# A token stage re-ordered, weight splitting by way of PSUM, and unread products on TensorE around a stage change

## The chip, the cores and the metric

The kernel runs on one core of one Trainium2 chip. The metric is the device time of one execution in microseconds (us), the median of the runs. PE is TensorE, ACT ScalarE, DVE VectorE, POOL GpSimd, SP SyncE. A *q* behind an engine's name (SPq, ACTq) is its queue, from which transfers are issued.

## The reference, cut to what matters

```
x = x + tanh(g_xattn) * attention(layernorm(x), ctx, ctx)      # 64 sequences of 64 rows, 16 heads of 16, causal
x = x + tanh(g_ffn)   * experts(layernorm(x))

experts(h):                                                    # 4096 tokens of 256 values
    probs = softmax(h @ gate_w)                                # 32 experts
    w, sel = top_k(probs, 8);  w = w / sum(w)
    # each expert takes at most 2048 of its tokens, in the order of the tokens
    y = (silu(xg @ w_gate) * (xg @ w_up)) @ w_down             # 256 -> 96 -> 256
    out[token] += w * y
```

All inputs and the output are float32.

## The kernel before, in words

The 4096 tokens are 32 tiles of 128 rows. There are three stages, and between the first and the second stands the end of a block, at which all engines meet.

**The token stage** (the block's functions, lines 237 to 1035) is written out by hand as 35 steps `k`; every engine has its own loop over `k`, and what an engine does in a step stands in its loop in the order in which it is done. In step `k` the scores of tile `k+1` are computed and masked (`scores`, `mask_max`), the exponentials of tile `k` are taken on ACT (`exps`, 16 instructions, one a head), the exponentials of tile `k-1` are turned on PE (`turn_exp`, two halves, each copied by ACT in `turned_exp`), multiplied with the values (`values`) and added to x (`attend` on DVE), and queries and keys of tile `k+2` are turned (`turn_qk`). Every second step, `k = 2g+3`, routes group `g`, which is tiles `2g` and `2g+1`: the second layer norm (`second_stats` on DVE, which also writes the normalised rows `xn2`), turned on PE (`turn_x`), the gate product (`gate`), the top 8 (`pick`), the marks of the chosen experts turned (`turn_marks`, `marks`), ranks and places (`places`), and `weigh`, whose last instruction writes the row numbers `slots` (line 801). POOL then writes the group's rows to the experts' lists in DRAM, `xg`, by 16 indirect transfers (`scatter`, line 1030), 256 in all. They use a ring of six tiles, `XR`.

Groups 0 to 2 (`EARLY`) are routed within their step; from group 3 on `turn_x`, `gate` and `pick` stand late in step `2g+3`, and `turn_marks`, `places` and `weigh` in the step behind it.

The experts' weights are 24 pieces of four experts (8 of w_gate, 8 of w_up, 8 of w_down), each loaded twice into five buffers `stage`. The first time DVE takes the largest absolute value (`maxima`, steps 9 to 27); from these a power of two is shared out in step 30 (`share`, `scales`). The second time ACT writes the scaled high part in float16 (`hi`, line 586), and DVE the rest, scaled weight minus high part, reading both from SBUF (`lo`, line 833): eight pieces in steps 31 to 34, sixteen behind the steps. Before every second load SP waits until the scatters of a tile near the end have landed (line 270: tile 24 for the first four pieces, tile 29 for the last four), and in the same queue stand the loads of the context, `cnat` and `cdup`.

Behind the steps the lists of the expert stage are made: counts on PE and DVE, `row_list`, `word_list`, `alive`, `pad_to`.

**The expert stage** takes 144 pairs of 128-row tiles from `xg`: load (`xt`), turn (`turn_rows`, line 1104), gate and up products (line 1115), silu, split, turn (line 1126), down product (line 1136), and an indirect transfer back to DRAM. SP issues one of the two loads of each of the first six pairs and ACT the other; from pair 6 on SP issues both. **The last stage** adds a token's eight results (PE and DVE) and stores.

## Time and profile before

| | us |
|---|---|
| median of 3 runs | 879.57 |
| lowest and highest | 877.68, 880.53 |
| the profiled execution | 880.42 |
| its span | 878.6 |
| of it the token stage | 0 to 399.0 |
| the expert stage | 399.0 to about 784 |
| the last stage | about 784 to 878.6 |

| engine | busy us | share of the span |
|---|---|---|
| PE | 687.4 | 78% |
| DVE | 708.2 | 81% |
| ACT | 569.9 | 65% |
| POOL | 544.2 | 62% |

PE's clock has two levels, 1.2 and 2.4 GHz, and the profile gives the granted one as a share of full speed: 1.00 is 2.4 GHz, 0.50 is 1.2 GHz. A row of the timeline shows a start, a duration (of all its instructions where a count above one stands behind it), the engine, the line, the operation with output and inputs, and in brackets how long the engine stood idle ahead of it and what ended that. Instructions of one engine overlap: the next may start a little before the one ahead has ended.

### The profile page before, as it was taken

The numbers are of one execution on the slowest core, as the hardware profiler recorded it, in microseconds if no ns is written. First come the engines' busy times: TensorE is split into PE (matmuls) and PEld (weight loads), VectorE is DVE, ScalarE is ACT, GpSimd is POOL, SyncE is SP. The second block draws the span as 40 slices with busy tenths as digits, with TensorE's granted clock in tenths as the row PEclk, the third lists the DMA queues.
The fourth block names the chain that finished last, engine by engine and source line by source line (L and its number), as shares of the span: only waits on it lengthen the run. The fifth ranks groups of instructions, "written<-read, shape, count | busy, mean of one in ns | idle before, by whom it ended". The sixth has DMA issues, their size and how long they took to land.

```text
span 878.6 us, 27031 instructions
## 1 busy us (share of the span) xinstructions
PE 687.4 (78%) x7391; PEld 550.2 (63%) x7391; DVE 708.2 (81%) x2214; ACT 569.9 (65%) x1475; POOL 544.2 (62%) x586
## 2 busy tenths in 40 slices
PE   3877777877877725205999999999999999968776
PEld 2655565665656624004787787788888777757554
DVE  7777899999999947772888888888888888867876
ACT  5877987887878826363777777777777777750000
POOL 3067747777777777780777777677777677770000
PEclk9998555555555555556999999999999999998999
DMA  8645656877663365694777777777777777798997
GB/s 236 185 158 186 192 178 224 263 253 236 196 219 140 122 211 182 217 279 128 211 224 221 222 222 216 220 222 228 225 226 226 225 221 224 224 357 341 422 422 321
DMA packets 138606, 202.63 MB, mean 231 GB/s; under 512 B 50656, under 2 KB 114144, under 8 KB 135136
## 3 DMA queue, kind: packets, MB, share of 16 engines
q1 hardware_dynamic: 106880, 118.15, 45.6%
q0 software_dynamic: 26112, 77.63, 23.4%
q10 hardware_dynamic: 5472, 5.13, 1.8%
q8 instruction: 68, 1.11, 0.6%
q14 instruction: 74, 0.61, 0.2%
HBM read 114.07 MB, written 86.77 MB: 229 GB/s over the span
## 4 chain that ended last, share of the span: by engine, by line
PE 43%; DMA 6%; DVE 4%; issue 2%; ACTq 1%; ACT 0%; DVEq 0%; SPq 0%
PE gu_ps L1115 20%; PE y_ps L1136 10%; PE xT_ps L1104 7%; DMA yl<-ytab 5%; PE hT_ps L1126 4%; PE y_ps L1162 1%; DVE yv L1275 1%; DVE xs L1282 1%; DVE ysum L1280 1%; DMA ytab<-yb,ids 1%; DVE ysum L1277 1%; ACTq L1194 0%; ACTq L1195 0%; DVE yb L1255 0%; ACT hb L1184 0%
## 5 line engine op out<-in xcount | busy, mean ns | idle before, releaser
L1293 POOL DMA_INDIRECT ytab<-yb,ids x288 | 277.8, 965 | 115.2 <-issue 80.3
L1030 POOL DMA_INDIRECT xg<-xrow,slots x256 | 257.7, 1007 | 129.0 <-issue 72.8
L1115 PE MATMUL gu_ps<-wgu,xT 128*128 x1728 | 193.0, 249 | 8.9 <-issue 1.8
L1115 PEld LDWEIGHTS gu_ps<-wgu,xT 128*128 128x128 f16 x1728 | 129.2, 97 | 69.0 <-issue 46.6
L561 ACT ACTIVATE pr<-sc,nmax 128x64 f32<-128x64 f32 x512 | 125.3, 339 | 0.9 <-DVE nmax L700 0.9
L1136 PE MATMUL y_ps<-wdn,hT 96*128 x864 | 118.2, 272 | 0.1
L1104 PE MATMUL xT_ps<-identh,xt 128*128 128x128 f16 x1152 | 89.2, 221 | 34.7 <-DMA xt<-xg 34.7
L1184 ACT ACTIVATE hb<-hf,wfac 128x192 f16<-128x192 f32 x144 | 65.5, 455 | 67.2 <-DVE hf L1240 67.2
L1240 DVE SCALAR_TENSOR_TENSOR hf<-gu_ps,xt,sg 128x96 f32<-128x96 f32 x288 | 83.5, 314 | 20.2 <-issue 19.4
L1255 DVE COPY yb<-y_ps 128x512 f32<-128x512 f32 x144 | 98.4, 683 | 0.8 <-PE y_ps L1136 0.8
L1104 PEld LDWEIGHTS xT_ps<-identh,xt 128*128 128x128 f16 x1152 | 75.3, 99 | 35.6 <-DMA xt<-xg 35.5
L1171 ACT ACTIVATE xT<-xT_ps 128x512 f16<-128x512 f16 x144 | 85.9, 597 | 15.1 <-issue 10.9
L1248 DVE SCALAR_TENSOR_TENSOR hb<-hf,wfac,hb 128x192 f16<-128x192 f32 x144 | 60.4, 420 | 35.3 <-ACT hb L1184 34.6
L1162 PE MATMUL y_ps<-yl,ident 128*128 128x256 f32 x256 | 65.4, 403 | 24.2 <-DMA yl<-ytab 16.1
L1190 ACT ACTIVATE hT<-hT_ps 96x512 f16<-96x512 f16 x144 | 82.6, 573 | 0.5 <-PE hT_ps L1126 0.5
L1136 PEld LDWEIGHTS y_ps<-wdn,hT 96*128 96x128 f16 x864 | 77.8, 97 | 7.8 <-issue 0.4
L409 PE MATMUL o_ps<-vpair,pT 128*64 128x34 f32 x1024 | 60.2, 296 | 24.6 <-ACT pT L542 24.6
L1177 ACT ACTIVATE sg<-gu_ps,pow 128x192 f32<-128x192 f32 x144 | 60.3, 418 | 29.4 <-PE gu_ps L1115 25.5
L409 PEld LDWEIGHTS o_ps<-vpair,pT 128*64 128x64 f32 x1024 | 55.7, 219 | 36.3 <-ACT pT L542 36.1
L1222 DVE COPY xT<-xT_ps 128x512 f16<-128x512 f16 x144 | 60.3, 419 | 17.7 <-PE xT_ps L1104 15.1
L1162 PEld LDWEIGHTS y_ps<-yl,ident 128*128 128x128 f32 x256 | 48.4, 198 | 41.1 <-DMA yl<-ytab 24.8
L1126 PE MATMUL hT_ps<-identh,hb 128*96 128x128 f16 x576 | 56.3, 220 | 1.4 <-DVE hb L1248 1.2
(186 smaller groups left out, 1075.7 us busy)
## 6 DMA issues: line engine op xcount, KB each, us to landing
xt<-xg SPq DMA_DIRECT2D x282, 152.0 KB
yl<-ytab SPq DMA_DIRECT2D x26, 1024.0 KB, 13.6
cdup<-in_ctx_dram SPq DMA_DIRECT2D x64, 128.0 KB
stage<-in_L_ffn_w_gate_dram SPq DMA_DIRECT2D x16, 384.0 KB, 5.3
stage<-in_L_ffn_w_up_dram SPq DMA_DIRECT2D x16, 384.0 KB, 4.4
stage<-in_L_ffn_w_down_dram SPq DMA_DIRECT2D x16, 384.0 KB, 5.0
xg<-zrow SPq DMA_DIRECT2D x32, 152.0 KB
ytab<-yb,ids POOLq DMA_INDIRECT x288
```

What stands on the lines that cost most here:

```text
L409: last = nc.tensor.matmul(o_ps[64 * h:64 * h + 64, c * 2 * (HD + 1):(c + 1) * 2 * (HD + 1)], pT[:, c, 64 * h:64 * h + 64], vpair[:, h, c, ...
L561: last = nc.scalar.activation(pr[b][:, h * S:(h + 1) * S], sc[b][:, h, :], ACT.Exp, bias=nmax[b][:, h:h + 1], scale=Q)
L1030: nc.gpsimd.indirect_dma_start(xg, bass.IndirectOffsetOnAxis(ap=slots[b][:, j % 2, c:c + 1], axis=0), xrow[:, j % XR, :], None).then_inc(s ...
L1104: last = nc.tensor.transpose(xT_ps[t][:, c, :], xt16[:, b, t, c * P:(c + 1) * P], identh[:, :])
L1115: last = nc.tensor.matmul(gu_ps[b][:, t * GU:(t + 1) * GU], xT[b][:, t, src + half, :], wgu[:, part, half, bass.ds(at, GU)], start=(i == 0 ...
L1126: last = nc.tensor.transpose(hT_ps[b][0:INTER, at:at + P], hb[b][:, t, part, :], identh[:, :])
L1136: last = nc.tensor.matmul(y_ps[b][:, t, :], hT[b][0:INTER, t, src, :], wdn[0:INTER, part, bass.ds(at, D)], start=(i == 0), stop=(i == 2))
L1162: last = nc.tensor.matmul(y_ps[t % 2][:, 0, :], ident32[:, :], yl[t % RC][:, r, :], start=(r == 0), stop=(r == 3))
L1171: nc.scalar.activation(xT[q % 2][:, 1, :, :], xT_ps[1][:, 0:4, :], ACT.Copy).then_inc(xT_hi, 1)
L1240: nc.vector.scalar_tensor_tensor(hf[b][:, t, :], gu_ps[b][:, t * GU + INTER:(t + 1) * GU], xt32[:, q % RX, t, bass.ds(e[t] + W_AT, 1)], sg ...
L1255: nc.vector.tensor_copy(yb[r][:, :, :], y_ps[q % 2][:, :, :]).then_inc(y_done, 1)
L1293: nc.gpsimd.indirect_dma_start(ytab_all, bass.IndirectOffsetOnAxis(ap=ids[q % RI][:, t:t + 1], axis=0), yb[r][:, t, :], None).then_inc(yb_ ...
```

## The change

Nine things, all of them in the token stage but the last two:

1. Every group is routed within its own step (`HALF = NG`; the old `EARLY` branch for all). For groups above 0, `turn_marks` comes behind `scores`, `places` behind `turn_qk`, `weigh` behind `mask_max`, and ACT's `gate_exps`, `marks` and `high` behind `exps`.
2. The second norm's rows `xn2` are written by ACT (`second_norm`, two instructions at the head of the step) instead of DVE; DVE makes one small operand `nmr2` more.
3. The scale of the scores moves into the copy of the queries, and the row maximum comes out negated, so one small instruction a tile goes from DVE (line 700), and the wait around it.
4. POOL takes the norms of tiles 2 to 4 and `spread_values` of tiles 0 to 3, ahead of its first scatter.
5. The maxima move to steps 4 to 19, the sharing to step 22 (it was 30).
6. The second pass over the weights: one piece a step in steps 23 to 30, two a step in 31 to 34 and eight behind the steps, two of these inside the making of the lists. Only the last eight pieces' loads wait for scatters (tiles 28 and 29).
7. Ahead of `lo`, PE copies the high part of each piece to PSUM by a product with the identity (`keep`, two products of 384 or 512 columns into half of `s_ps`), and `lo` reads it there in two halves.
8. Unread products: behind each of the last six copied pieces six products of 512 columns into `turn`, and six ahead of the first `turn_rows` of the expert stage into `y_ps`.
9. ACT issues a load of only the first three pairs; SP issues both loads from pair 3 on.

```diff
+            hi_ps = s_ps[:, 2:4, :]
-            EARLY = 3
-            MAX_PER_STEP = {k: 2 if k % 2 else (1 if k in (14, 18, 22, 26) else 0) for k in range(9, 28)}
+            EARLY, HALF = 1, NG
+            MAX_PER_STEP = {k: 1 if k % 2 else 2 for k in range(FIRST_MAX, 20)}
...
-            MAX_LAST, SHARE_AT = 27, NT - 2
-            SPLIT_OF = {NT - 1 + i: range(2 * i, 2 * i + 2) for i in range(4)}
-            SPLIT_LAST = range(8, 3 * NWP)
+            MAX_LAST, SHARE_AT = 19, 22
+            ALONE = NT - 2 - SHARE_AT
+            SPLIT_OF = {SHARE_AT + 1 + i: range(i, i + 1) for i in range(ALONE)}
+            SPLIT_OF.update({NT - 1 + i: range(ALONE + 2 * i, ALONE + 2 * i + 2) for i in range(4)})
+            SPLIT_LAST = range(ALONE + 8, 3 * NWP)
...
-                if n >= 3 * NWP:
+                if n - 3 * NWP in SPLIT_LAST:
                     j = NT - 8 + (n - 3 * NWP) // 4
                     sp.wait_ge(scat[j % XR], 16 * TOP_K * (j // XR + 1))
...
+                    def keep(i):
+                        pe.wait_ge(hi_made, i + 1)
+                        rows, dst = stage_shape(i), split_dst(i, 0)
+                        for c in range(2):
+                            wait(pe, lo_done, 2 * i - 1 + c)
+                            nc.tensor.matmul(split_keep(i, c), identh[0:rows, 0:rows], half_of(i, dst, c),
+                                             start=True, stop=True).then_inc(hi_done, 1)
...
+                        for i in split_pieces(k):
+                            pe.wait_ge(sc_done, min(k + 2, NT))
+                            keep(i)
...
+                    for i in SPLIT_LAST[2:]:
+                        keep(i)
+                        for _ in range(WARM):
+                            nc.tensor.matmul(turn[:, :, :].rearrange("p c n -> p (c n)"), identh[:, :], wgu[:, 0, 0, 0:512],
+                                             start=True, stop=True)
...
+                    def second_norm(g):
+                        act.wait_ge(rstd2_made, g + 1)
...
+                        for t in range(2):
+                            nc.scalar.activation(xn2[t][:, :], xs[:, 2 * g + t, :], ACT.Identity, bias=nmr2[:, t:t + 1],
+                                                 scale=rstd2[:, t:t + 1]).then_inc(xn2_done, 1)
...
-                        nc.vector.tensor_reduce(smax[:, :], sc[b][:, :, :], AX.X, ALU.max).then_inc(max_done, 1)
-                        dve.wait_ge(max_done, j + 1)
-                        nc.vector.tensor_scalar(nmax[b][:, :], smax[:, :], -Q, None, ALU.mult).then_inc(nmax_done, 1)
+                        nc.vector.tensor_reduce(nmax[b][:, :], sc[b][:, :, :], AX.X, ALU.max, negate=True).then_inc(nmax_done, 1)
...
-                        dve.wait_ge(hi_done, i + 1)
...
+                        for c in range(2):
+                            dve.wait_ge(hi_done, 2 * i + c + 1)
+                            nc.vector.scalar_tensor_tensor(half_of(i, l, c), half_of(i, src, c),
+                                                           inv2[0:rows, i // NWP:i // NWP + 1], split_keep(i, c),
+                                                           ALU.mult, ALU.subtract).then_inc(lo_done, 1)
...
+                    spread_values(0)
+                    norm(2)
+                    norm(3)
+                    spread_values(1)
+                    norm(4)
+                    spread_values(2)
+                    spread_values(3)
...
-                        for t in range(2 if q >= RX else 1):
+                        for t in range(2 if q >= 3 else 1):
...
-                    for q in range(RX):
+                    for q in range(3):
```

ACT in step 5 of the kernel before, which routes group 1 (`xn_0`, `xn_1` are `xn2`; `xrow` is `high`, `ex` and `mkT` are `gate_exps` and `marks`):

```order
L544 ACTIVATE pT<-pT_ps 128x512 [waits pv_done,tp_done]
L568 ACTIVATE xTf<-turn 128x512 [waits lg_done,xt2_done]
L542 ACTIVATE pT<-s_ps 128x512 [waits tp_done]
L574 ACTIVATE xrow<-xn_0 128x256 [waits xn2_done]
L574 ACTIVATE xrow<-xn_1 128x256 [waits xn2_done]
L584 ACTIVATE ex<-lg 128x64 [waits weigh_step,pick_step]
L579 ACTIVATE mkT<-r_ps 32x256 [waits place_done,mkT_done]
L561 ACTIVATE pr<-sc,nmax 128x64 [waits tp_done,nmax_done]
```

The same engine in step 23 of the changed kernel, which routes group 10 and splits piece 0 at its end:

```order
L613 ACTIVATE xn_0<-xs,nmr,rstd 128x256 [waits xl_done,xt2_done,rstd2_made]
L613 ACTIVATE xn_1<-xs,nmr,rstd 128x256
L587 ACTIVATE pT<-pT_ps 128x512 [waits pv_done,tp_done]
L619 ACTIVATE xTf<-turn 128x512 [waits lg_done,xt2_done]
L585 ACTIVATE pT<-s_ps 128x512 [waits tp_done]
L604 ACTIVATE pr<-sc,nmax 128x64 [waits tp_done,nmax_done]
...
L575 ACTIVATE xn<-xs,nmr,rstd 128x256 [waits tqk_done,rstd_made]
L644 ACTIVATE wgu<-stage,inv 128x4x96 [waits scale_step,stage_in4]
L644 ACTIVATE wgu<-stage,inv 128x4x96
L587 ACTIVATE pT<-pT_ps 128x512 [waits pv_done,tp_done]
```

The exponentials (line 561, now 604) no longer stand behind four small instructions; ahead of the copies `pT` of the next step stand the two instructions of `hi`.

PE at the end of an odd step and the start of the next, before:

```order
L450 MATMUL r_ps<-mk,onesb 128x32
L452 MATMUL r_ps<-cum_run,onesb 128x32 x2
L400 MATMUL pT_ps<-identf,pr 128x128 [waits pT_done,exp_done]
L400 MATMUL pT_ps<-identf,pr 128x128 x3
L400 MATMUL s_ps<-identf,pr 128x128 [waits sc_done,pT_done,exp_done]
```

and now, at the end of step 23:

```order
L470 MATMUL r_ps<-mk,onesb 128x32
L472 MATMUL r_ps<-cum_run,onesb 128x32 x2
L480 MATMUL s_ps<-wgu,identh 128x384 [waits hi_made,sc_done]
L480 MATMUL s_ps<-wgu,identh 128x384
L420 MATMUL pT_ps<-identf,pr 128x128 [waits pT_done,exp_done]
L420 MATMUL pT_ps<-identf,pr 128x128 x3
L420 MATMUL s_ps<-identf,pr 128x128 [waits sc_done,pT_done,exp_done]
```

The two products of `keep`, which wait for ACT's `hi`, stand ahead of the turned exponentials of the next step. Behind the lists PE had nothing left before; it now reads, to the end of the block and past it:

```order
L548 MATMUL s_ps<-sc,onesf 128x288
L480 MATMUL s_ps<-wdn,identh 96x512 [waits lo_done,hi_made,xTf_done]
L480 MATMUL s_ps<-wdn,identh 96x512 [waits lo_done]
L553 MATMUL turn<-wgu,identh 128x512 x6
...
L553 MATMUL turn<-wgu,identh 128x512 x6
L316 UNCONDITIONAL_BRANCH
L1173 UNCONDITIONAL_BRANCH [waits barrier_Pool_Activation_PE_DVE_SP_release]
L1218 MATMUL y_ps<-wgu,identh 128x512 x6
L1180 MATMUL xT_ps<-identh,xt 128x128 [waits xt_in0]
```

Between a piece's copy and the next stand the six unread products, and six more ahead of the first turned rows.

## Rows read from the trace of the kernel before

**Rows 1.** Busy time by stretch: start:end, length, engines (count), granted clock, DMA share, GB/s.

```profile
120.00:300.00 180.00, 138.04 (x1609) 111.71 (x1607) 167.19 (x559) 149.24 (x486) 136.05 (x141) 0.51 0.62 206
...
399.00:413.00 14.00, 7.92 (x58) 6.67 (x58) 3.30 (x12) 3.25 (x7) 0.29 (x1) 0.52 0.52 145
413.00:784.00 371.00, 362.87 (x4254) 295.59 (x4253) 311.13 (x994) 273.62 (x570) 271.32 (x282) 1.00 0.75 225
```

**Rows 2.** The scatters: durations in ns, first and last start; then two of them.

```profile
L1030 POOL DMA_INDIRECT xg<-xrow,slots x256: 954/960/5463, 48.4 to 395.9; - x128
...
120.15 0.96 POOL L1030 DMA_INDIRECT xg<-xrow,slots  x1 [9.63 <-DVE slots L801]
...
371.31 5.46 POOL L1030 DMA_INDIRECT xg<-xrow,slots  x1 [0.30 <-issue]
```

**Rows 3.** Timeline: SP's queue and ACT's values copy around the stall.

```profile
265.29 1.25 SPq L315 DMA_DIRECT2D cdup<-in_ctx_dram  x2
316.57 1.02 SPq L273 DMA_DIRECT2D stage<-in_L_ffn_w_gate_dram  x2
...
323.17 0.85 ACT L553 ACTIVATE vpair<-cdup 64x256 f32<-64x256 f32 x2 [12.00 <-DMA cdup<-in_ctx_dram]
```

**Rows 4.** Timeline: steps 5 to 8, with the routing of group 2.

```profile
65.35 3.91 ACT L561 ACTIVATE pr<-sc,nmax 128x64 f32<-128x64 f32 x16
...
72.61 3.93 ACT L561 ACTIVATE pr<-sc,nmax 128x64 f32<-128x64 f32 x16
...
79.02 0.74 DVE L743 TENSOR_SCALAR xn<-xs,mv,rstd 128x256 f32<-128x256 f32 x2
...
86.19 3.91 ACT L561 ACTIVATE pr<-sc,nmax 128x64 f32<-128x64 f32 x16
...
89.57 0.17 DVE L801 TENSOR_SCALAR slots<-slot 128x16 int32<-128x16 f32 x1
```

**Rows 5.** Groups of instructions, 140.9 to 297 us: count, busy us, mean ns, idle before.

```profile
L808 DVE TENSOR_REDUCE wmax<-stage 128x1 f32<-128x768 f32 (+1 forms) x20 | 20.3, 1046 | 0.0
...
L532 ACT ACTIVATE xn<-xs,nmr,rstd 128x256 f32<-128x256 f32 x16 | 9.5, 595 | 0.0
```

**Rows 6.** Timeline: pieces of work that the change moves.

```profile
20.34 2.70 DVE L661 BATCH_NORM_STATS2 stats<-xs 128x6 f32<-128x256 f32 x8
...
242.50 1.12 PE L424 MATMUL turn<-identf,xn 128*128 128x128 f32 x4 [1.07 <-DVE xn L743]
...
328.24 1.06 PE L400 MATMUL s_ps<-identf,pr 128*128 128x128 f32 x4
...
329.84 3.92 ACT L561 ACTIVATE pr<-sc,nmax 128x64 f32<-128x64 f32 x16
...
335.63 2.12 ACT L594 ACTIVATE wgu<-stage,inv 128x384 f16<-128x384 f32 x4
```

**Rows 7.** Timeline: the end of the token stage.

```profile
357.06 0.17 DVE L801 TENSOR_SCALAR slots<-slot 128x16 int32<-128x16 f32 x1
...
370.57 5.36 DVE L840 SCALAR_TENSOR_TENSOR wgu<-stage,inv,wgu 128x384 f16<-128x384 f32 x10
...
392.20 2.58 DVE L843 SCALAR_TENSOR_TENSOR wdn<-stage,inv,wdn 96x1024 f16<-96x1024 f32 x2 [0.51 <-ACT wdn L597]
```

**Rows 8.** Timeline: the start of the expert stage.

```profile
399.01 0.29 POOL L1287 CAST ident<-identh 128x128 f32<-128x128 f16 x1 [2.13 <-POOLq L297]
399.88 5.99 ACTq L1195 DMA_DIRECT2D xt<-xg  x6
...
402.90 1.03 PE L1104 MATMUL xT_ps<-identh,xt 128*128 128x128 f16 x8 [34.71 <-DMA xt<-xg]
...
404.21 1.14 PE L1115 MATMUL gu_ps<-wgu,xT 128*128 x6 [0.28 <-DVE xT L1222]
405.92 0.60 ACT L1171 ACTIVATE xT<-xT_ps 128x512 f16<-128x512 f16 x1 [10.94 <-issue]
...
410.99 0.95 PEld L1104 LDWEIGHTS xT_ps<-identh,xt 128*128 128x128 f16 x8
```

More of the change, by code:

```diff
@@ L49, in build @@
     SOON = 6
+    WARM = 6
     Q = HD ** -0.5
@@ L491, in _ @@
                             turn_qk(k + 2)
-                        if g is not None and not early:
+                        if g is not None and not soon:
                             gate(g)
+                        if soon and g > 0:
+                            places(g)
                         if behind is not None:
@@ L638, in _ @@
                             marks(behind)
-                        if has(k):
+                        if k >= VALUES_ON_POOL and has(k):
                             spread_values(k)
@@ L890, in _ @@
                             scales()
-                        if g is not None and not early:
+                        if g:
                             low(2 * g)
@@ L909, in _ @@
                             maxima(i)
-                        if g is not None and not early:
+                        if g is not None and not soon:
                             pick(g)
@@ L1032, in scatter, with norm, spread_values @@
                                 xrow[:, j % XR, :], None).then_inc(scat[j % XR], 16)
+                    def norm(j):
+                        pool.wait_ge(rstd_made, sum(1 for a, _ in LOADS if a <= j))
+                        wait(pool, tqk_done, j - 1)
+                        nc.gpsimd.tensor_scalar(xn[j % 2][:, :], xs[:, j, :], rstd[:, j:j + 1], nmr[:, j:j + 1],
+                                                ALU.mult, ALU.add).then_inc(xn_done, 1)
+                        pool.wait_ge(xn_done, j + 1)
+                    def spread_values(j):
+                        pool.wait_ge(cdup_in[j], 32)
+                        wait(pool, pv_done, j)
+                        src = cdup[j][:, :, :].rearrange("p h (c a d) -> p h c a d", a=2, d=HD)
+                        for half in range(2):
+                            rows = slice(64 * half, 64 * half + 64)
+                            nc.gpsimd.tensor_copy(vpair[rows, :, :, half, 0:HD], src[rows, :, :, half, :]).then_inc(
+                                v_done if half else v_half, 1)
+                            if half:
+                                pool.wait_ge(v_done, j + 1)
+                            else:
+                                pool.wait_ge(v_half, j + 1)
+                    assert VALUES_ON_POOL <= RINGC and ON_POOL == (2, 3, 4)
+                    pool.wait_ge(v_set, 3)
+                    pool.wait_ge(consts_set, 2)
+                    pool.wait_ge(tables_set, 7)
+                    spread_values(0)
[5 more added lines that the diff above has]
+                    spread_values(3)
                     for j in range(NT):
@@ L1139, in down @@
                         last.then_inc(y_made, 1)
+                    for _ in range(WARM):
+                        nc.tensor.matmul(y_ps[0][:, :, :].rearrange("p t d -> p (t d)"), identh[:, :], wgu[:, 0, 0, 0:512],
+                                         start=True, stop=True)
                     turn_rows(0)
```

168 lines of the change are left out of this document (90 added, 78 removed).

## The prediction

> **What bounds the kernel now.** I read the busy time by stretch first, then who waited for whom, then the timeline of the places that the change touches. The span is 878.6 us, and the profiled execution took 880.42, 1.8 more for what lies around the span and 0.9 above the median of 879.57; my sum is made against 880.42 and 0.9 taken off at the end. In the expert stage PE is busy 362.87 of 371.00 us at the full clock [rows 1], and the change leaves its loop alone. So the time is made or lost in the token stage, whose end is the start of the next block at 399.01 [rows 8], and in the first pairs behind it.
>
> Two chains run through the token stage. One is POOL's 256 scatters: 0.96 us each and 0.30 of issue, from 48.4 to 395.9 [rows 2]; sixteen of them, one group, are 20.2 us. The other is the round of ACT, PE and DVE that makes the groups. DVE was busy 167.19 of 180.00 us from 120 to 300 [rows 1]. From exponentials to exponentials, step 5 to step 7 took 86.19 - 65.35 = 20.8 us [rows 4]. POOL stood still 9.63 us at 120.15 [rows 2], where routing moves one step back. And SP issued nothing from about 266 to 316.57 because of a load behind the wait for tile 24's scatter, until ACT stood 12.00 us for the context [rows 3].
>
> **The change part by part.** I follow the exponentials of the odd steps, since all hangs on them, and use the same rows before and after.
>
> *Start.* POOL's copies and norms take three ACT instructions out of each of the first steps, of which DVE's chain of statistics hides most; exponentials of step 3 come 1.3 us sooner, those of step 5 at 59.3 instead of 65.35 [rows 4], since the small instructions now stand behind them. POOL did no such copy before; its 128x128 casts were 0.29 [rows 8], ACT's halves 0.85 for two [rows 3], so the eleven cost it 3 to 9 us before 46, where it only waits: nothing.
>
> *The round of two steps.* The even step's exponentials run 3.9 us, from 72.61 to 76.5. DVE could start xn2 at 79.02, 2.5 after that end [rows 4]; now ACT makes it, behind 0.2 for the new operand, in two instructions of 0.6 [rows 5], to 3.8. Turning takes PE 1.12 at the lower clock, the second half of the turned exponentials behind it 1.06 [rows 6], and its copy keeps ACT for 0.5: the odd exponentials start at 6.5. The copy of the turned rows, 0.60 like the one at 405.92 [rows 8], runs beside. Before it was 9.7 (86.19 less 76.5) [rows 4]. The four small instructions fall behind the odd exponentials, and ACT waits 0.6 there for the turned marks: the next even ones start 9.2 after the odd, where 7.3 was usual (65.35 to 72.61) [rows 4]. Sum 3.9 + 6.5 + 9.2 = 19.6 against 20.8. From step 5 to step 31 are 13 rounds: 254.8 us.
>
> *DVE's load.* Per round it loses two small instructions and xn2's 0.74 [rows 4], and in steps 4 to 19 has three maxima of 1.05 [rows 5] where 2.5 were. That leaves it about 18.4 busy of 19.6, so what comes on top shows: four statistics of 0.34 each [rows 6] in steps 7, 9, 15 and 17, and the whole chain of them (3 us) in 11 and 19. They push `attend`, and so xn2, by 1.1 to 3: about +10.
>
> *Sharing in step 22.* PE waits for DVE's maximum between two steps, behind `mask_max`, ahead of the turned exponentials: +3.
>
> *Splitting inside the steps.* ACT's `hi` is 1.06 for two instructions [rows 6] and stands last in the step. PE's `keep` waits for it, and behind `keep` in PE's order stand the turned exponentials, which used to be done while ACT was still busy with queries and norms. So at the end of an odd step come in a row: hi 1.1, two products of 0.32, two halves of turned exponentials 1.1 and 1.0 [rows 6], a copy 0.5, with the handovers 4.5, where before 1.0 stood: +3.4. At the end of an even step xn2 hides part: +1.7. Steps 23 to 30 hold four of each: +20. If PE hid behind ACT altogether only ACT's own 8 x 1.06 = 8.5 would be left; that is the lower bound. The price of a product is from six of 192 columns in 1.14 us [rows 8], some 0.16 each, taken by columns; their latency bounds it at 0.5 from above, which adds 3 over the eight pieces.
>
> So the exponentials of step 31 start at 59.3 + 254.8 + 10 + 3 + 20 = 347, against 329.84 [rows 6], although the stall of 12 us and POOL's gap of 9.6 are gone. SP's queue no longer passes a scatter wait before the context's loads are all out.
>
> *From there to the block's end.* Before, the last `slots` came 23.3 after the exponentials' end (357.06 less 333.76) [rows 6, 7]; the new order has one step less but four pieces with handovers: 24.3. Lists were ready 13.4 later, at 370.57 [rows 7], with 2.2 of splitting in them; now six pieces at 1.3 (10 instructions took 5.36, two of w_down 2.58 [rows 7]) and the handovers are in or ahead: 20.3. Then six pieces, each with its unread products: 512 columns at 0.43 us by the price above, six of them 2.6 at the lower clock, and half of it, 1.3, at the full one. PE's clock was 0.52 for 399 to 413 and 1.00 behind it [rows 1], PE having worked almost without a break from 402.90 [rows 8]; I take the full clock from the third piece on, which makes 11.7 (9 if from the first, 17 if never). Block's end: 347 + 3.9 + 24.3 + 20.3 + 11.7 + 0.4 = 407.6, which is 8.6 later than 399.01. POOL's last group starts at 375 and ends by 396: not last any more.
>
> *Start of the expert stage.* ACT issued six loads in 5.99 us, and its first copy came at 405.92, 2 us behind the turned rows of 402.90 to 403.9 [rows 8]; with three issues it is free in time. The third pair was turned at 410.99, 8.1 behind the first [rows 8]. A pair takes 2.6 us in the loop (144 pairs from 402.9 to the stage's end near 784, [rows 1]), two of them 5.2, a little less where the down product is still missing, so with ACT free and PE at the full clock the third comes 4.9 behind: -3.2. The six products ahead of the first fit into the 3.9 us that the first load takes: nothing; without that cover 1.3 to 2.6. SP's nine issues instead of six put pair 3's second load near 404.1, needed at 410.
>
> Sum: +8.6 - 3.2 = +5.4 on 880.42, or 885.8; less 0.9, **885 us**.
>
> **A rule beside the rows.** One scatter took 5.46 us at 371.31, just beside ten uninterrupted `lo` of 5.36 at 370.57 [rows 2, 7] where the median is 0.96: 4.5 us lost. The Trainium skill (SBUF — State Buffer, "Who interferes with whom") says that a DVE instruction with two SBUF inputs holds a port that it shares with GpSimd for its whole length. By that rule the change, whose `lo` reads one operand from PSUM, would give POOL at least these 4.5 us back, which is worth as much on the clock only where POOL is the bound (the first rival); the row at 371.31 agrees with the rule.
>
> **The rivals.** *POOL stays the bound* (faster). If the rounds stay under 20.2 us with the splits in them, scatters run from 46.3 without a gap and, where no `lo` reads two operands in SBUF beside them [rows 2, 7], without the slow ones: 256 x 1.26 = 322.6, to 369, +3 for the first round and 2 to land. With the pieces behind the lists the block ends at 374 to 384, 15 to 25 sooner; less the 3.2 of the start that is 851 to 861, as a point 857. For it: the gap and the stall are surely gone, and POOL was the last before. Against it: a round with splits is 24.7 by the rows. It decides at 20.2 us a round. *The splits hide* (faster). If `hi` and `keep` cost only ACT's 8.5 and the statistics fit in DVE's gaps, 20 us come off the end of step 31, but the lists and pieces behind remain: 866 to 876. *Nothing to measure:* the round is 19.3 and not 19.6 and the clock is full earlier, 5 to 8 us off: 877 to 882. *The clock does not come* (slower): the unread products only lengthen the way from piece to piece, 3.5 us each against 1.3, and PE starts the expert stage at the lower clock all the same: +5 and +1: 891 to 893. That they do nothing at all for the clock, but are hidden, is inside my own case, 1 us.
>
> **How the numbers follow.** POOL bound 0.14, splits hidden 0.21, nothing to measure 0.15, my forecast (882.3 to 890) 0.39, clock not raised or a slower round 0.11. The range should leave out no more than two in ten: from 865, which leaves out the POOL case, to 893. A measurement of this kernel tells 0.3% (2.6 us) from no change; faster by more 0.14 + 0.21 = 0.35, within 0.15, slower by more 0.39 + 0.11 = 0.50.
>
> **What would show it.** ACT's exponentials: step 5 near 59, from there 19.6 a round to step 22, about 24.7 from step 23 to 31, and PE's turned exponentials waiting for `keep`. Slots of the last group near 375 (351 if POOL is the bound) and POOL idle ahead of groups 11 to 15. The last `lo` ends the block, not POOL's last scatter. No scatter of over 1.3 us. The clock back at 1.00 before the expert stage's first turned rows, and the third pair turned 8.8 us behind the block's start, not 12. What would make it wrong: rounds with splits under 22 us, or DVE taking the statistics without pushing the norm.

## The result, and the profile of the changed kernel

| | before | changed |
|---|---|---|
| median, us | 880.39 (20 runs, 876.96 to 883.01) | 876.70 (20 runs, 874.33 to 878.96) |
| profiled execution's span | 878.6 | 872.7 |
| block's end (POOL's cast) | 399.01 [rows 8] | 396.42 |
| from there to the third pair turned | 12.13 | 9.74 |

The ratio is 0.9958, 95% interval 0.9947 to 0.9969: 0.42% faster. The prediction was 885 us, slower, with 865 to 893 as its range; the sign was wrong. The profiled execution of the changed kernel took 874.50 us, 2.2 below its median, so the two spans lie further apart than the medians. Of the 5.9 us between the spans 2.6 lie ahead of the block's end and 2.4 in the three pairs behind it. The 0.9 left lie in the 466.5 us behind that, where both kernels do the same; in the experiments below that stretch took up to 470.4 us with the same code, so nothing is read from it.

Busy time by stretch, in the columns of [rows 1], for the same 180 us of the token stage and for the first 14 us behind the block's end:

```profile
120.00:300.00 180.00, 122.24 (x1491) 100.31 (x1490) 148.50 (x507) 150.51 (x471) 131.90 (x137) 0.57 0.65 213
396.40:410.40 14.00, 10.22 (x95) 7.74 (x96) 4.75 (x16) 5.04 (x10) 0.29 (x1) 0.88 0.54 151
```

DVE has 18.7 us less to do in the first stretch than before (148.5 against 167.2) [rows 1], ACT as much as before: DVE is no longer the fullest engine there. In the first 14 us of the expert stage the granted clock is 0.88, where 0.52 was; how much of that is the unread products' and how much the loads' is taken up below.

Timeline of ACT over the round of steps 5 and 7, which answers to [rows 4], then around the exponentials of step 31, which answer to [rows 6]:

```profile
59.62 3.91 ACT L604 ACTIVATE pr<-sc,nmax 128x64 f32<-128x64 f32 x16
...
64.15 0.37 ACT L630 ACTIVATE mkT<-r_ps 32x256 bf16<-32x256 bf16 x1 [0.46 <-PE r_ps L459]
...
68.49 3.93 ACT L604 ACTIVATE pr<-sc,nmax 128x64 f32<-128x64 f32 x16
...
74.82 1.08 ACT L613 ACTIVATE xn<-xs,nmr,rstd 128x256 f32<-128x256 f32 x2
...
77.11 0.60 ACT L619 ACTIVATE xTf<-turn 128x512 f32<-128x512 f32 x1 [0.72 <-PE turn L442]
77.96 0.60 ACT L585 ACTIVATE pT<-s_ps 128x512 f32<-128x512 f32 x1 [0.26 <-PE s_ps L420]
78.45 3.91 ACT L604 ACTIVATE pr<-sc,nmax 128x64 f32<-128x64 f32 x16
...
218.32 1.09 ACT L613 ACTIVATE xn<-xs,nmr,rstd 128x256 f32<-128x256 f32 x2 [2.98 <-DVE nmr L788]
...
221.97 3.91 ACT L604 ACTIVATE pr<-sc,nmax 128x64 f32<-128x64 f32 x16
...
335.79 0.60 ACT L587 ACTIVATE pT<-pT_ps 128x512 f32<-128x512 f32 x1 [1.85 <-PE pT_ps L420]
...
337.99 3.91 ACT L604 ACTIVATE pr<-sc,nmax 128x64 f32<-128x64 f32 x16
```

From step 5 to step 7 the round took 78.45 - 59.62 = 18.83 us, and from 13 to 15 it was 18.85. These are rounds whose exponentials no statistics and no splits push. Step 21 is a hindered one: ACT stood 2.98 us for the second norm's operand, which DVE made late, having done the first norm's chain of statistics (3 us) at the end of its step 19; `stats_even` below tests this. In step 31 ACT stood 1.85 us for turned exponentials that waited behind `keep`.

The end of step 23 on ACT and PE, with the piece split in it:

```profile
251.48 1.11 ACT L644 ACTIVATE wgu<-stage,inv 128x384 f16<-128x384 f32 x2
...
252.74 0.80 PE L480 MATMUL s_ps<-wgu,identh 128*128 128x384 f16 x2 [3.73 <-ACT wgu L644]
...
253.33 1.06 PE L420 MATMUL pT_ps<-identf,pr 128*128 128x128 f32 x4
...
254.43 0.60 ACT L587 ACTIVATE pT<-pT_ps 128x512 f32<-128x512 f32 x1 [1.83 <-PE pT_ps L420]
...
255.77 3.92 ACT L604 ACTIVATE pr<-sc,nmax 128x64 f32<-128x64 f32 x16
```

It reads as the order of instructions had it: `hi`, then the two products of `keep`, then the turned exponentials, with ACT idle 1.83 us. At the end of step 24, an even one, it idled 1.09.

The end of the token stage and the start of the next, which answer to [rows 7, 8]:

```profile
365.42 0.36 DVE L846 TENSOR_SCALAR slots<-slot 128x16 int32<-128x16 f32 x1
...
384.38 2.77 PE L553 MATMUL turn<-wgu,identh 128*128 128x512 f16 x6
...
385.84 0.19 DVE L1011 CAST word_list<-lw 1x72 int32<-1x72 f32 x1
...
389.37 1.40 DVE L884 SCALAR_TENSOR_TENSOR wdn<-stage,inv,s_ps 96x512 f16<-96x512 f32 x2 [0.44 <-PE s_ps L480]
389.38 1.46 PE L553 MATMUL turn<-wgu,identh 128*128 128x512 f16 x6
...
391.10 1.40 DVE L884 SCALAR_TENSOR_TENSOR wdn<-stage,inv,s_ps 96x512 f16<-96x512 f32 x2 [0.33 <-PE s_ps L480]
...
396.42 0.29 POOL L1366 CAST ident<-identh 128x128 f32<-128x128 f16 x1 [9.51 <-POOLq L316]
396.44 1.46 PE L1218 MATMUL y_ps<-wgu,identh 128*128 128x512 f16 x6 [0.41 <-PEq L316]
...
400.50 0.68 PE L1180 MATMUL xT_ps<-identh,xt 128*128 128x128 f16 x8 [2.60 <-DMA xt<-xg]
...
401.60 2.10 PE L1191 MATMUL gu_ps<-wgu,xT 128*128 x12 [0.42 <-DVE xT L1301]
...
406.16 0.61 PE L1180 MATMUL xT_ps<-identh,xt 128*128 128x128 f16 x8
```

The last of these rows is the third pair turned. In the kernel before it is this one; the row at 410.99 [rows 8] is of the weight loads that go with it and start a little earlier:

```profile
411.14 1.06 PE L1104 MATMUL xT_ps<-identh,xt 128*128 128x128 f16 x8
```

Six unread products take 2.77 us at 1.2 GHz (the first set, at 384.38) and 1.46 at 2.4 GHz (from the second set on). A piece takes 1.73, from one `lo` at 389.37 to the next at 391.10. POOL had nothing to do for 9.51 us ahead of the block's end: it no longer sets it. And PE, at 2.4 GHz when it turned the first rows (0.68), fell back to 1.2 GHz for the first gate and up products (2.10).

The scatters, in the columns of [rows 2]:

```profile
L1075 POOL DMA_INDIRECT xg<-xrow,slots x256: 954/960/1191, 47.4 to 385.9; - x128
```

The longest took 1.19 us, where one of 5.46 was [rows 2].

### The profile page after: what moved, and what is told of

Its sections match the earlier page's. It is cut to its first block, busy times and chain, and to the rows that moved or that the text cites. A ratio compares the mean times of both kernels' runs of the same rounds, so it can differ in the third digit from the quotient of the medians.

```text
span 872.7 us, 27204 instructions
## 1 busy us (share of the span) xinstructions
PE 704.6 (81%) x7481; PEld 555.9 (64%) x7481; DVE 694.9 (80%) x2174; ACT 582.9 (67%) x1504; POOL 541.5 (62%) x597
## 4 chain that ended last, share of the span: by engine, by line
PE 42%; DMA 6%; DVE 4%; issue 2%; ACT 0%; DVEq 0%; SPq 0%; ACTq 0%
PE gu_ps L1191 20%; PE y_ps L1212 10%; PE xT_ps L1180 7%; DMA yl<-ytab 6%; PE hT_ps L1202 4%; PE y_ps L1241 1%; DVE yv L1354 1%; DVE xs L1361 1%; DVE ysum L1359 1%; DVE ysum L1356 1%; DMA xt<-xg 0%; DVE yb L1334 0%; DVE xT L1301 0%; DVE hf L1319 0%; ACT hb L1263 0%
## 5 line engine op out<-in xcount | busy, mean ns | idle before, releaser
L1075 POOL DMA_INDIRECT xg<-xrow,slots x256 | 247.5, 967 | 96.2 <-issue 74.3
L1319 DVE SCALAR_TENSOR_TENSOR hf<-gu_ps,xt,sg 128x96 f32<-128x96 f32 x288 | 83.1, 313 | 21.0 <-issue 20.3
L429 PE MATMUL o_ps<-vpair,pT 128*64 128x34 f32 x1024 | 57.9, 289 | 17.9 <-ACT pT L585 17.9
L429 PEld LDWEIGHTS o_ps<-vpair,pT 128*64 128x64 f32 x1024 | 53.6, 212 | 25.3 <-ACT pT L585 24.4
```

The costliest lines, as they stand in the source:

```text
L429: last = nc.tensor.matmul(o_ps[64 * h:64 * h + 64, c * 2 * (HD + 1):(c + 1) * 2 * (HD + 1)], pT[:, c, 64 * h:64 * h + 64], vpair[:, h, c, ...
L1075: nc.gpsimd.indirect_dma_start(xg, bass.IndirectOffsetOnAxis(ap=slots[b][:, j % 2, c:c + 1], axis=0), xrow[:, j % XR, :], None).then_inc(s ...
L1319: nc.vector.scalar_tensor_tensor(hf[b][:, t, :], gu_ps[b][:, t * GU + INTER:(t + 1) * GU], xt32[:, q % RX, t, bass.ds(e[t] + W_AT, 1)], sg ...
```

## The experiments

Each ratio is to the kernel before as measured beside that run, where its median was between 880.39 and 881.16 us; so ratios are to be compared rather than medians. The changed kernel stands at 0.9958. An "expected" text was written before its run. Items 6 to 9 of the change have runs that bear on them; items 1 to 5 were not undone one by one, so how the shorter round is shared among them is not shown.

| kernel | median us | ratio | 95% interval |
|---|---|---|---|
| no_unread | 876.70 | 0.9958 | 0.9943 to 0.9972 |
| sixteen_ahead | 877.66 | 0.9959 | 0.9942 to 0.9976 |
| before_three_loads | 877.34 | 0.9964 | 0.9951 to 0.9977 |
| six_loads | 878.17 | 0.9973 | 0.9959 to 0.9988 |
| before_no_early_wait | 879.47 | 0.9992 | 0.9978 to 1.0006 |
| half_values | 875.22 | 0.9943 | 0.9924 to 0.9961 |
| stats_even | 871.03 | 0.9893 | 0.9875 to 0.9911 |
| lo_from_sbuf | 871.59 | 0.9896 | 0.9876 to 0.9915 |
| no_split_23_30 | 870.71 | 0.9890 | 0.9872 to 0.9909 |
| keep_deferred | 865.35 | 0.9829 | 0.9813 to 0.9845 |
| both | 859.62 | 0.9758 | 0.9737 to 0.9779 |
| both_no_unread | 858.38 | 0.9746 | 0.9727 to 0.9766 |

### What the unread products do

**no_unread**

```diff
-    WARM = 6
+    WARM = 0
```

> The changed kernel with no unread products at all. In the changed kernel a piece of the last six takes 1.73 us, of which lo is 1.40: the next copy stands behind the six unread products. Theory A (they delay the copies and give the clock back at the start of the expert stage, the two about even): the last six pieces take 1.45 us each, 1.5 to 2 us less up to the block's end, and the first gate and up products and turned rows run at 1.2 GHz, 1 to 2 us more to the third pair; the whole within 1 us of the changed kernel, ratio to the kernel before 0.994 to 0.997. Theory B (the prediction's: without them each end costs its copies at the lower clock and the start of the stage too): 3 us or more slower than the changed kernel, ratio 0.999 or above.

Timeline of its last pieces and of its turned rows:

```profile
386.75 1.40 DVE L884 SCALAR_TENSOR_TENSOR wdn<-stage,inv,s_ps 96x512 f16<-96x512 f32 x2 [0.16 <-PE s_ps L480]
...
388.31 1.40 DVE L884 SCALAR_TENSOR_TENSOR wdn<-stage,inv,s_ps 96x512 f16<-96x512 f32 x2 [0.16 <-PE s_ps L480]
...
394.76 0.29 POOL L1366 CAST ident<-identh 128x128 f32<-128x128 f16 x1 [8.58 <-POOLq L316]
...
404.83 0.61 PE L1180 MATMUL xT_ps<-identh,xt 128*128 128x128 f16 x8
```

A piece takes 1.56 us, not the 1.45 expected but less than 1.73, although the copies run at 1.2 GHz: DVE waits 0.16 for a copy instead of 0.33, which stood behind the unread products. The third pair is turned 10.07 behind the block's end instead of 9.74, 0.3 later where 1 to 2 were expected. The ratio is the changed kernel's own. Theory A holds for the whole, with both of its parts smaller than it said: the unread products give no time that can be measured.

**sixteen_ahead**

```diff
-                    for _ in range(WARM):
+                    for _ in range(16):
                         nc.tensor.matmul(y_ps[0][:, :, :].rearrange("p t d -> p (t d)"), identh[:, :], wgu[:, 0, 0, 0:512],
```

> The changed kernel with sixteen unread products instead of six ahead of the first turned rows (the ones behind the pieces stay). In the changed kernel PE stood idle 2.60 us between the six products and the first turned rows (the load lands at 400.50), and the first twelve gate and up products took 2.10 us, at 1.2 GHz. Sixteen products of 0.243 us reach to 400.3. Theory A (the clock fell because of this idle stretch): the first twelve gate and up products take about 1.4 us, the second turned rows 0.65, the third pair is turned about 1 us sooner behind the block's start (8.7 instead of 9.7), the whole 1 us faster than the changed kernel. Theory B (it fell for what PE did before, or falls at any change of work): 2.1 us again, no difference.

Timeline of PE behind its block's end:

```profile
396.86 3.61 PE L1218 MATMUL y_ps<-wgu,identh 128*128 128x512 f16 x16 [0.41 <-PEq L316]
...
401.01 0.62 PE L1180 MATMUL xT_ps<-identh,xt 128*128 128x128 f16 x8 [0.53 <-DMA xt<-xg]
...
402.11 1.45 PE L1191 MATMUL gu_ps<-wgu,xT 128*128 x12 [0.48 <-DVE xT L1301]
...
405.80 0.61 PE L1180 MATMUL xT_ps<-identh,xt 128*128 128x128 f16 x8
```

With the gap filled the clock stays at 2.4 GHz: 1.45 us for twelve products instead of 2.10, and the third pair 8.97 behind the block's end (396.83) instead of 9.74. The 0.8 us are seen in the trace alone; the run's ratio is no lower than the changed kernel's, and they are below what it could show. It doesn't settle that the idle stretch alone is the cause: in `keep_deferred` PE stood 2.77 us at the same place behind six products, and its twelve products took 1.43.

### The loads at the start of the expert stage

**before_three_loads**, the kernel before with item 9 alone:

```diff
-                        for t in range(2 if q >= RX else 1):
+                        for t in range(2 if q >= 3 else 1):
...
-                    for q in range(RX):
+                    for q in range(3):
```

> The kernel before with item 9 alone: ACT issues three loads at the start of the expert stage instead of six, SP nine instead of six. Theory A (ACT's six issues of 5.99 us hold its first copy to 405.92): first copy 2 us sooner, third pair turned at 409.0 to 409.6 instead of 410.99, the whole 1.4 to 2 us faster than the kernel before, ratio 0.998. Theory B (what the changed kernel gained at this place, 2.3 us from the block's start to the third pair turned, came from the clock): at most 0.5 us.

Timeline of its start of the expert stage:

```profile
399.03 0.29 POOL L1287 CAST ident<-identh 128x128 f32<-128x128 f16 x1 [2.14 <-POOLq L297]
399.89 2.56 ACTq L1195 DMA_DIRECT2D xt<-xg  x3
...
408.42 0.61 PE L1104 MATMUL xT_ps<-identh,xt 128*128 128x128 f16 x8
```

The third pair is turned 9.39 behind the block's end, where 12.13 was, without any unread product. 1.8 of these 2.7 us are there at the second pair, turned at 405.99 where it was 407.78, as ACT no longer keeps PE waiting for its copy. The other 0.9 goes with the clock: PE was now at 2.4 GHz for its second set of gate and up products (1.37 us, where the kernel before took 2.10) and for the third pair's turn (0.61, where 1.06 was). That the clock rose sooner because PE no longer waited is likely and not shown by itself. The whole is 0.36% faster, more than the 0.2% expected. **six_loads** takes the same item out of the changed kernel.

> The changed kernel with item 9 undone: ACT issues six loads again at the start of the expert stage, and SP six. Theory A (item 9 alone brings what the changed kernel gained at this place, as it brought 3.4 us in the kernel before, where the third pair was turned 9.4 us behind the block's start): third pair turned 11.5 to 12 us behind the block's start instead of 9.72, the whole 2 to 3.5 us slower than the changed kernel, at 879 to 880, so that of the change without item 9 next to nothing is left. Theory B (the unread products' clock brings it): at most 0.8 us slower.

Its third pair turned:

```profile
408.08 0.61 PE L1180 MATMUL xT_ps<-identh,xt 128*128 128x128 f16 x8
```

There the third pair was turned 11.42 behind the block's end (408.08 less 396.66), 1.7 later than in the changed kernel and 0.7 sooner than in the kernel before, and the ratio went from 0.9958 to 0.9973, some 1.3 us, less than the 2 to 3.5 expected; the two intervals overlap. So most of the gain at this place (1.7 of 2.4 us) is that of the loads. What share the loads have in the whole change, 1.3 us by this run or 3.2 by the other, of 3.7, the intervals don't tell.

### The kernel before was POOL's

**before_no_early_wait**

```diff
-                if n >= 3 * NWP:
+                if n - 3 * NWP in SPLIT_LAST:
```

> The kernel before with one condition changed: the loads of the second pass for the first eight pieces no longer wait for scatters, so that the context's loads are not held in SP's queue. Theory A (POOL, which worked without a gap from 142 to 325, is the bound, and the stall of 12.00 us took only the 1.80 us from it that it idled at 326.88): ACT's exponentials of step 31 start about 12 us sooner, at 317 to 319, and the whole is 1 to 4 us faster, ratio 0.996 to 0.999. Theory B (the stall lies on the path): 8 us or more.

Timeline of its exponentials of step 31 and its last scatter:

```profile
319.05 3.91 ACT L561 ACTIVATE pr<-sc,nmax 128x64 f32<-128x64 f32 x16
...
394.62 0.96 POOL L1030 DMA_INDIRECT xg<-xrow,slots  x1 [0.30 <-issue]
```

ACT's exponentials of step 31 came at 319.05 instead of 329.84, and DVE's last `lo` ended at 387.16 instead of 394.78, but POOL's last scatter started at 394.62 and the block ended at 398.07. A stall of 12 us taken out of ACT was worth 0.7 us, not told from nothing: theory A, a little below its lower end. So the change could gain at most a few us by the removal of the stall alone, and all else it did to the groups counted only as far as it got ahead of POOL.

### The rounds

**stats_even**, the statistics of tiles 16 to 31 one step later:

```diff
-                            if k == max(0, a - 9):
+                            if k == max(0, a - 9 + (i > 2)):
...
-                            if i > 2 and k == a - 9:
+                            if i > 2 and k == a - 8:
...
-                            if i > 2 and k == a - 7:
+                            if i > 2 and k == a - 6:
...
-                            if i > 2 and k == a - 5:
+                            if i > 2 and k == a - 4:
```

> The changed kernel with the first norm's statistics moved one step on, from odd to even steps (8, 10, 12 and 16, 18, 20). In the changed kernel the odd exponentials of steps 9, 11, 13, 17, 19 and 21 start 11.2 to 13.1 us behind the even ones, where 9.96 is the way without hindrance (steps 7 and 15); together 11.7 us. Theory A (DVE's statistics in an odd step push the norm of the next even step): most of that goes, 6 to 11 us, or comes back partly, up to half, as later picks beside two maxima in the even steps; exponentials of step 21 at 212 to 218 instead of 222, the whole 4 to 9 us faster than the changed kernel. Theory B (POOL, which from 70 to 252 us never stood still over 0.31 us, holds the rounds of that stretch at 20.2 on the mean by its ring of six tiles): no change in step 21.

Its exponentials of step 21:

```profile
214.99 3.92 ACT L604 ACTIVATE pr<-sc,nmax 128x64 f32<-128x64 f32 x16
```

The exponentials of step 21 started at 214.99 instead of 221.97, 7.0 us sooner, those of step 31 at 332.67; the whole came 5.7 us below the changed kernel. The statistics did push the norm as theory A said. POOL, which in the changed kernel worked without a gap from 70 us to 252, did not hold the rounds there, as they became shorter with the same scatters.

**half_values** leaves out the second half of ACT's copy of the values, so that half of the values are those of an earlier tile:

```diff
-                        for half in range(2):
+                        for half in range(1):
                             rows = slice(64 * half, 64 * half + 64)
                             last = nc.scalar.activation(vpair[rows, :, :, half, 0:HD], src[rows, :, :, half, :], ACT.Copy)
```

> The changed kernel without the second half of ACT's copy of the values (one instruction of 0.43 us a step, from step 4 on; so half of the values are those of an earlier tile). Theory A (a round without hindrance, 18.8 us where the prediction had 19.6, is ACT's own chain of instructions): step 5 to step 7 takes 17.9 to 18.2 us instead of 18.83, step 13 to 15 likewise; in the rounds in which DVE's statistics hinder (7 to 13, 15 to 21) less than that comes off. The whole 3 to 9 us faster. Theory B (PE's or DVE's part sets that round): less than 0.3 us from 5 to 7.

Timeline of ACT between step 5 and step 7:

```profile
64.44 0.39 ACT L561 ACTIVATE qT<-turn 128x256 f32<-128x256 f32 x1 [0.36 <-PE turn L392]
...
73.94 1.09 ACT L613 ACTIVATE xn<-xs,nmr,rstd 128x256 f32<-128x256 f32 x2 [0.74 <-DVE nmr L788]
```

The exponentials of steps 5 and 7 started at 58.87 and 77.58: 18.71 us, 0.12 less, and theory A falls; the whole is 1.3 us below the changed kernel by the ratios, where it had 3 to 9. The two waits, which the changed kernel does not have in this round, show where the rest went: ACT, with 0.4 us less to do in each step, stood 0.36 for PE's turned queries and 0.74 for DVE's second norm. So ACT's row of instructions, PE's turns and DVE's chain end within a few tenths of each other there, and no one of them alone sets the round.

### What the splits in the steps cost

**keep_deferred**, PE's copies behind the next step's turned exponentials:

```diff
-                        for i in split_pieces(k):
-                            pe.wait_ge(sc_done, min(k + 2, NT))
-                            keep(i)
...
                             turn_exp(k - 1, 1)
+                        for i in split_pieces(k - 1):
+                            pe.wait_ge(sc_done, min(k + 1, NT))
+                            keep(i)
                         if soon:
                             gate(g)
...
+                    for i in split_pieces(STEPS - 1):
+                        keep(i)
```

> The changed kernel with PE's copies (keep) of a step's piece moved behind the turned exponentials of the next step, ahead of the gate products, where PE waits for ACT anyway. In the changed kernel ACT stood 1.83 us at the end of an odd step and 1.09 at the end of an even one for turned exponentials that stood behind keep and so behind hi (254.43 and 265.27). Theory A (this order, hi, then keep, then the turned exponentials, is what the splits cost in the steps): a round with splits takes 20.5 to 21.5 us instead of 23.5, the exponentials of step 31 start 8 to 12 us sooner, at 326 to 330, and the whole is 6 to 10 us faster than the changed kernel, the last scatter ending within 2 us of the block's end. Theory B (ACT's own two instructions of hi and DVE's lo are the cost): step 31 at 335 or later, the whole at most 3 us faster.

Timeline of ACT and PE at the end of step 25, then the exponentials of step 31:

```profile
273.15 1.11 ACT L645 ACTIVATE wgu<-stage,inv 128x384 f16<-128x384 f32 x2
...
274.16 0.58 ACT L588 ACTIVATE pT<-pT_ps 128x512 f32<-128x512 f32 x1
...
274.36 0.48 PE L480 MATMUL s_ps<-wgu,identh 128*128 128x384 f16 x2 [1.71 <-issue]
...
327.66 3.91 ACT L605 ACTIVATE pr<-sc,nmax 128x64 f32<-128x64 f32 x16
```

There is no wait ahead of ACT's copy of the turned exponentials any more. Steps 23 to 31 took 83.1 us (327.66 less 244.52) where the changed kernel took 93.8: of 18.5 us that the splits cost, 10.7 were the order on PE. The 7.8 left are about the size of ACT's own eight pieces of `hi`, the 8.5 that the prediction had as its lower bound; no run takes `hi` out by itself. The whole is 11 us faster than the changed kernel, a little more than expected. The last scatter started at 378.75 and ended 5.1 us ahead of the block's end at 384.81, not within 2.

**no_split_23_30**

```diff
-            ALONE = NT - 2 - SHARE_AT
+            ALONE = 0
```

> The changed kernel without the eight pieces in steps 23 to 30: two a step in 31 to 34 as before, sixteen behind the steps, of which fourteen behind the lists; the sharing stays in step 22. Theory A (a piece in a step costs about what it takes in the tail): rounds of 19 to 20 us in steps 23 to 31 instead of 23.5, exponentials of step 31 at 320 to 324, the lists at 368 to 371, then fourteen pieces of 1.73, 24 us; block's end 392 to 396 against 396.4, the whole 0 to 4 us faster than the changed kernel. Theory B (the splits in the steps hide behind other work, as the second rival of the prediction had it): step 31 within 4 us of 338 and eight pieces more behind the lists, block's end 405 to 410, 10 us slower.

Its exponentials of step 31:

```profile
319.72 3.92 ACT L604 ACTIVATE pr<-sc,nmax 128x64 f32<-128x64 f32 x16
```

The exponentials of step 31 came at 319.72, so eight pieces in the steps cost 18.3 us; the fourteen behind the lists went from 366.26 to 390.44, 1.73 each on the mean, and the block ended at 390.90 instead of 396.42. Theory A, with more gain than it gave: 6.0 us for at most 4.

**lo_from_sbuf**

```diff
-                            dve.wait_ge(hi_done, 2 * i + c + 1)
+                            dve.wait_ge(hi_made, i + 1)
...
-                                                           inv2[0:rows, i // NWP:i // NWP + 1], split_keep(i, c),
+                                                           inv2[0:rows, i // NWP:i // NWP + 1], half_of(i, split_dst(i, 0), c),
```

PE's calls of `keep` are gone with it.

> The changed kernel without keep: lo reads the high part from SBUF as in the kernel before, waits for hi alone, and PE's two copies a piece are gone (the unread products stay behind each of the last six pieces). This undoes item 7 alone. Theory A (keep's place in PE's order costs ACT the 1.83 us and 1.09 us at the ends of the steps, and the reading from PSUM gives POOL little while POOL is not the bound): exponentials of step 31 at 326 to 330 as with keep_deferred, scatters beside runs of lo longer than 1.2 us again, the whole 865 to 870. Theory B (the port that lo and the scatters share is worth more than keep's place): POOL loses 0.3 us or more at every lo and several us at runs of them, its last scatter ends after 392, the whole at or above the changed kernel's 876.7.

Timeline of its last pieces (DVE) and last scatters (POOL):

```profile
370.54 8.03 DVE L877 SCALAR_TENSOR_TENSOR wdn<-stage,inv,wdn 96x512 f16<-96x512 f32 x12
371.29 8.12 POOL L1068 DMA_INDIRECT xg<-xrow,slots  x1 [0.30 <-issue]
...
387.30 0.96 POOL L1068 DMA_INDIRECT xg<-xrow,slots  x1 [0.30 <-issue]
390.40 0.29 POOL L1359 CAST ident<-identh 128x128 f32<-128x128 f16 x1 [2.14 <-POOLq L316]
```

The exponentials of step 31 came at 325.67 and the twelve `lo` behind the lists took 8.03 us without a gap. Beside them one scatter took 8.12, seven more of 0.96 followed, and POOL ended the block at 390.40, 11.8 us behind the last `lo`. So both theories have a part: the exponentials come 12 us sooner, and the scatter gives 7.2 back. Together these runs price `keep`: where the changed kernel has it, it costs some 5 us more than it gives (876.70 against 871.59); out of the turned exponentials' way it gives some 6 (865.35). Some of the 6 is another thing: without the copies the unread products ran earlier, PE was at 1.2 GHz at the block's end, and the third pair was turned 10.50 behind it instead of 9.74. The Trainium skill (SBUF — State Buffer, "Who interferes with whom") says that a DVE instruction with two SBUF inputs contends with a GpSimd one that reads SBUF. Both traces agree: 8.12 us here, where `lo` has two inputs in SBUF, against at most 1.19 in the changed kernel, where it has one.

### Together

**both** is `keep_deferred` and `stats_even` in one kernel, **both_no_unread** the same with `WARM = 0`.

> keep_deferred and stats_even together: the copies of a step's piece behind the next turned exponentials, and the first norm's statistics in even steps. Theory A (the two costs, 10.3 us of step 31 and 5.3 to 7 us, lie in different steps and add, until POOL is the bound): exponentials of step 31 at 320 to 323, scatters from 70 us to the end without a gap over 0.5 us, the last at 374 to 378, block's end 379 to 383 against 384.8 of keep_deferred alone, the whole 859 to 864. Theory B (POOL's ring of tiles already sets keep_deferred): within 1.5 us of its 865.35.

> The kernel both without any unread product. Theory A (as in no_unread, the shorter last pieces and the lower clock at the start about cancel): within 1.5 us of both; the last pieces take 1.56 us each instead of 1.73. Theory B (with the block's end set by POOL or by the last weight's load instead of the pieces, only the loss of the clock is left): 1 to 2 us slower than both.

Timeline of `both` around step 31 and at the block's end:

```profile
319.37 3.92 ACT L605 ACTIVATE pr<-sc,nmax 128x64 f32<-128x64 f32 x16
...
373.82 0.96 POOL L1076 DMA_INDIRECT xg<-xrow,slots  x1 [0.30 <-issue]
377.49 0.29 POOL L1367 CAST ident<-identh 128x128 f32<-128x128 f16 x1 [2.70 <-POOLq L316]
```

The two gains add: by the ratios 17.6 us in all against the changed kernel, where 11.4 and 5.7 stood alone. From 69.2 us to its last scatter POOL never stood over 0.5 us, and DVE's last `lo` ended at 377.03: POOL and the pieces now end the stage together, 1.5 us ahead of what was expected. Without the unread products the kernel measured 1.2 us less, inside both intervals. Both are faster than the kernel before, by 2.4 and 2.5%, and than the changed one, by 2.0 and 2.1%.

## Why the prediction was wrong

I take its steps with the profile of the changed kernel beside them.

| step | predicted | in the trace |
|---|---|---|
| exponentials of step 5 | 59.3 | 59.62 |
| thirteen rounds | 13 x 19.6 = 254.8 | 13 x 18.83 = 244.8 |
| statistics on DVE | +10 | 162.35 from step 5 to 21, less 8 x 18.83: +11.7 |
| sharing in step 22 | +3 | +3.4 |
| splits in steps 23 to 30 | +20 | 93.84 less 4 x 18.83: +18.5 |
| exponentials of step 31 | 347 | 337.99 |
| to the last `slots` | +28.2 | +27.4 |
| to the lists | +20.3 | +20.6 |
| six pieces and the end | +12.1 | +10.4 |
| block's end | 407.6 | 396.4 |
| third pair turned, behind it | 12 - 3.2 = 8.8 | 9.7 |

**The term that failed is the round of two steps**, "Sum 3.9 + 6.5 + 9.2 = 19.6". It is 3.9 + 6.0 + 8.9 = 18.8. Its parts were summed with too much between them. In the routed step ACT's two instructions of the norm start 2.4 us behind the even exponentials and not 2.7, and take 1.08 together and not 1.2, as the second starts 0.1 before the first has ended; turning the rows and the second half of the exponentials takes 2.1 and not 2.2. Behind the odd exponentials the small instructions and the wait for the marks add 1.6 and not 1.9; the wait was 0.46 and not 0.6. Four per cent of a term looked harmless. It is multiplied by thirteen: 10.0 us, more than the 5.4 by which the forecast was slower, so its sign hung on this term. The prediction had given this very case, a shorter round and an earlier clock, a chance of 0.15 under "nothing to measure", but let it take only 0.3 us off a round; it gave 0.35 to faster by more than 0.3%, and measured is 0.42%. Neither of its two signs of being wrong came: the rounds with splits are above 22 us, and the statistics do push the norm.

**The second error is the six pieces**, 1.7 us. The clock came with the second set of products and not with the third piece, and by `no_unread` it hardly matters: DVE's 1.40 of `lo` sets the piece, and the products delay the copy.

**Right were the order of events and most prices**: the statistics (11.7 for 10; `stats_even`), the sharing, the splits and their cause, `keep` ahead of the turned exponentials (18.5 for 20; `keep_deferred` and `no_split_23_30`), the last `lo` and not POOL ending the block, no scatter over 1.3 us, SP's stall gone. That the errors of the statistics and of the splits, +1.7 and -1.5, nearly cancel is luck. *POOL stays the bound* did not happen, since the splits' rounds were 23.2 to 23.8 us, above the 20.2 at which it decides. *The splits hide* did not happen either; `keep_deferred` shows that they would have if placed otherwise, and gives 865.35 where that rival had 866 to 876. That the two totals lie close says little, as the rival had rounds of 19.6 us and the statistics hidden, and the run has rounds of 18.8 and the statistics in.

**Half right was the start of the expert stage**: -2.4 for -3.2. The part put down to ACT's issues is shown by `before_three_loads`, -2.7 without any unread product. The full clock from the first turned rows on, which the sum had, was not there: PE fell back to 1.2 GHz for the products at 401.60 and the second pair's turn at 403.50, and `sixteen_ahead` shows 0.8 us for it.

## What to carry to other kernels

A round that repeats thirteen times must be priced to a few tenths, by laying its instructions into a timeline with the overlaps that the rows show, and the range should come from that error times the count. When work is added to a loop, look at what stands behind the added instruction in each engine's own order: here the two products of a piece, 0.8 us together, cost 10.7 us over eight steps because they waited for `hi` and the turned exponentials stood behind them; moved behind those, they left no wait on ACT there. And try the cheapest item of a large change by itself: two numbers changed in the loads of the kernel before gave 0.9964, where all nine items together gave 0.9958; the intervals overlap.

## What the runs showed of the hardware

- A scatter beside a run of DVE instructions with two SBUF operands was held for the whole run and not for one of them: 5.46 us beside ten [rows 2, 7] and 8.12 beside twelve, while these DVE instructions themselves were not slower (0.67 us each of the twelve, where the same with one operand in PSUM took 0.70). Beside single ones of 1.28 us, the last scatters of the kernel before took up to 1.88 us (at 388.70).
- The clock fell from 2.4 to 1.2 GHz at the start of the expert stage in the changed kernel (PE idle 2.60 us behind six products), in `both` (2.37) and in `six_loads` (2.83), stayed in `keep_deferred` (2.77), and stayed with the gap filled (0.53). So the length of the gap alone does not decide; what does is open. It is worth 0.8 us here.
- Taking 0.4 us a step from ACT, the fullest engine of the round, shortened the round by 0.12 us (`half_values`).
